# Two stacked recurrences, the second moved from eight slots behind the first to six

### What does this kernel compute?

```python
# layer one, h_t from cond_1024
gate = jax.nn.sigmoid(h @ Wh.T + z_t @ Wz.T + b)
h_new = jnp.tanh(h * leak + gate * z_t)
# layer two, its input x is x + (outputs of layer one), its first state cond_1024 too
next_h = jnp.tanh(xw_t + prev_h @ Wh)          # xw = x @ Wx + b
# the result
x = x + layer_one(cond_1024, x, ...)
x = x + layer_two(x, cond_1024, ...)
```

### What does the change do?

Layer two runs 6 slots behind layer one. The input products of layer one stand in the slots with remainder 0 and 3 by four, those of layer two in those with remainder 1 (one block before and one behind layer two's product) and 2 (two blocks before it, none behind). Layer two's input pieces are rounded and cut in even slots, on ScalarE behind layer one's state, and layer one's pieces in odd slots. The weights of layer two are rounded and cut in slots 1 to 5. The matmuls of zeros are moved. The steps that are done by halves in layer two stay those from 120 on (ALONE).

```diff
-LAG = 8
+LAG = 6
...
-SLOTS0, SLOTS1 = (0, 1), (2, 3)
+SLOTS0, SLOTS1 = (0, 3), (1, 2)
...
-ROUNDS = (0, 1, 2, 1, 1, 1, 1, 1)
-CUTS = ((0, 0), (0, 1), (1, 1), (1, 1), (1, 1), (1, 1), (1, 2), (2, 2))
+ROUNDS = (0, 2, 2, 1, 2, 1)
+CUTS = ((0, 0), (0, 2), (2, 1), (2, 1), (2, 2), (2, 2))
...
-SECOND_FROM = 5
-
-FILL = (0, 0, 2, 3, 0, 0, 3)
-LATE_FILL = {120: 2, 121: 2, 124: 2, 125: 2, 128: 3, 129: 3, 130: 1, 131: 1, 132: 3, 133: 3, 134: 3}
+SECOND_FROM = 3
+
+FILL = (0, 0, 2, 3)
+LATE_FILL = {120: 2, 123: 2, 124: 2, 127: 2, 128: 3, 129: 1, 130: 1, 131: 3, 132: 3}
...
-    ALONE = T - LAG
+    ALONE = T - 8
...
+                elif t % 4 == SLOTS1[0]:
+                    d = t // 4 - 1
+                    if 0 <= d < N1:
+                        lots = [(1, d, 0, range(K))], [(1, d, 1, range(K))]
                 else:
                     d = t // 4 - 1
-                    if 0 < d < N1:
-                        g = 2 * SLOTS1.index(t % 4)
-                        lots = [(1, d, g, range(K))], [(1, d, g + 1, range(K))]
-
-                if t == SECOND_FROM + 2:
-                    lots = [(1, 0, 0, range(K))], [(1, 0, 1, range(K))]
-                if t == LAG:
-                    lots = [(1, 0, 2, range(K)), (1, 0, 3, range(K)), *lots[0]], lots[1]
+                    if 0 <= d < N1:
+                        lots = [(1, d, 2, range(K)), (1, d, 3, range(K))], []
                 yield t, (t if t < T else None), (t - LAG if t >= LAG else None), lots
 
         def pieces_of(at):
 
-            if at % 2 == 0:
-                chunk = at // CHUNK[0] + 2
-                first = [(0, chunk * CHUNK[0] // PIECE + at % CHUNK[0] // PIECE)] if chunk < N0 else []
-                return first + ([(1, 1)] if at == SECOND_FROM + 1 else [])
+            chunk = at // CHUNK[0] + 2
+            if at % 2 and chunk < N0:
+                return [(0, chunk * CHUNK[0] // PIECE + at % CHUNK[0] // PIECE)]
+            return []
+
+        def second_pieces_of(at):
             if at == SECOND_FROM:
                 return [(1, 0)]
-            return [(1, (at - 3) // 2)] if SECOND_FROM < at <= T + 1 else []
+            return [(1, (at - 2) // 2)] if at % 2 == 0 and SECOND_FROM < at <= T else []
...
+                for piece in second_pieces_of(at):
+                    round_piece(*piece)
                 for n in second_pieces(ROUNDS, at):
...
-                for piece in pieces_of(at):
+                for piece in (*pieces_of(at), *second_pieces_of(at)):
                     cut_piece(*piece)
```

More of the change, by code:

```diff
@@ L71, in cond_recurrences @@
     N0, N1 = T // CHUNK[0], T // CHUNK[1]
-    assert T % CHUNK[0] == 0 and x.shape[0] == P and K == 4 and LAG % 4 == 0
+    assert T % CHUNK[0] == 0 and x.shape[0] == P and K == 4 and LAG == 6
     HALVES = (range(K // 2), range(K // 2, K))
@@ L490, in _ @@
                 if at in LATE_FILL:
-                    spare_bank = acc0_bank[0][0] if at < T else acc1_bank[0]
-                    if at < T:
+                    spare_bank = acc0_bank[0][0] if at < T - 3 else acc1_bank[0]
+                    if at < T - 3:
                         pe.wait_ge(z_made[0], nth(0, ALONE - 1))
```

### Where does the old version spend its time?

One profiled execution on the slowest core, in us unless ns is written; L12 is line 12 of the kernel. 1 busy time (PEld: TensorE's weight loads), 2 busy tenths in 40 slices (PEclk: granted clock), 3 DMA queues, 4 the chain that ended last, 5 costly groups with the idle time before them and its releaser, 6 DMA issues.

```text
span 356.6 us, 23466 instructions; the slowest of 8 cores (350.9 to 356.6 us)
## 1 busy us (share of the span) xinstructions
PE 339.2 (95%) x10082; PEld 317.5 (89%) x10082; DVE 261.3 (73%) x1283; ACT 239.5 (67%) x1178; POOL 116.8 (33%) x330
## 2 busy tenths in 40 slices
PE   6967789999999999999999999999999999999996
PEld 2546658999999999999999999999999999999974
DVE  3573888998897977777777777777777777677743
ACT  2241665776777777777777777777777777767742
POOL 2000221333333333333333333333333333333311
PEclk9676856999999999999999999999999999999999
DMA  7994000000000000010000010000000010001000
GB/s 149 329 292 179 2 3 5 4 33 8 4 33 6 35 4 34 5 35 5 34 6 33 6 35 4 34 6 11 27 6 33 5 35 6 33 5 36 4 33 32
DMA packets 5432, 14.12 MB, mean 40 GB/s; under 512 B 720, under 2 KB 976, under 8 KB 5328
## 3 DMA queue, kind: packets, MB, share of 16 engines
q1 hardware_dynamic: 5328, 12.62, 11.3%
HBM read 8.43 MB, written 4.19 MB: 35 GB/s over the span
## 4 chain that ended last, share of the span: by engine, by line
PE 87%; DVE 6%; DMA 2%; ACT 2%; issue 2%; SPq 0%; POOLq 0%; POOL 0%; ACTq 0%; DVEq 0%
PE acc L384 29%; PE acc L374 26%; PE acc L354 16%; PE acc L356 8%; PE acc L350 3%; DMA w_in<-wz 2%; PE acc L314 1%; PE acc L498 1%; PE acc L302 1%; DVE x_peak_parts L656 1%; DVE z L762 1%; DVE arg L775 1%; DVE h_parts L783 1%; DVE w_lo_rec L721 1%; ACT gate L561 1%
## 5 line engine op out<-in xcount | busy, mean ns | idle before, releaser
L762 DVE TENSOR_REDUCE z<-acc 128x32 f32<-128x64 f32 (+1 forms) x389 | 94.3, 244 | 67.8 <-PE acc L384 46.9
L354 PE MATMUL acc<-x_parts,w_hi_in 128*128 128x128 f16 (+1 forms) x768 | 120.9, 244 | 0.0
L374 PE MATMUL acc<-h_parts,w_in 128*128 128x16 f16 x2816 | 110.4, 169 | 0.9 <-ACT h_parts L602 0.6
L356 PE MATMUL acc<-x_parts,w_lo_in 128*128 128x64 f16 (+1 forms) x768 | 110.8, 206 | 0.0
L384 PE MATMUL acc<-h_parts,w_in 128*128 128x32 f16 x2816 | 107.6, 176 | 0.3
L883 POOL TENSOR_TENSOR x_leaked<-h,leak 128x64 f32<-128x64 f32 x127 | 42.7, 336 | 190.1 <-DVE h_parts L783 190.1
L374 PEld LDWEIGHTS acc<-h_parts,w_in 128*128 128x128 f16 x2816 | 92.8, 96 | 5.5 <-ACT h_parts L602 3.3
L384 PEld LDWEIGHTS acc<-h_parts,w_in 128*128 128x128 f16 x2816 | 89.6, 96 | 0.8 <-DVE h_parts L783 0.3
L354 PEld LDWEIGHTS acc<-x_parts,w_hi_in 128*128 128x128 f16 x768 | 71.6, 99 | 2.9
L356 PEld LDWEIGHTS acc<-x_parts,w_lo_in 128*128 128x128 f16 x768 | 71.8, 100 | 0.0
L561 ACT ACTIVATE gate<-z 128x32 f32<-128x32 f32 x256 | 51.0, 201 | 26.9 <-DVE z L762 11.4
(11 more groups left out here) (91 smaller groups left out, 287.7 us busy)
## 6 DMA issues: line engine op xcount, KB each, us to landing
out<-outs SPq DMA_DIRECT2D x15, 256.0 KB, 2.2
x_in<-x SPq DMA_DIRECT2D x5, 512.0 KB, 16.6
w_rec<-wh SPq DMA_DIRECT2D x4, 512.0 KB, 11.3
x_in<-x SPq DMA_DIRECT2D x6, 256.0 KB, 9.4
w_in<-wz SPq DMA_DIRECT2D x2, 512.0 KB, 6.2
w_in<-wx SPq DMA_DIRECT2D x2, 512.0 KB, 10.1
out<-outs SPq DMA_DIRECT2D x1, 192.0 KB, 2.7
out<-outs SPq DMA_DIRECT2D x1, 64.0 KB, 1.6
```

The lines of the kernel that those rows point to most:

```text
L354: nc.tensor.matmul(acc, w_hi[layer][W_IN][:, k, cols], x_parts[:, :, :, k, :], start=False, stop=False, skip_group_check=True)
L356: mm = nc.tensor.matmul(acc[:, 0], w_lo[layer][W_IN][:, k, cols], x_parts[:, 0, :, k, :], start=False, stop=False, skip_group_check=True)
L374: mm = nc.tensor.matmul(acc[:, 0, at, :], w_rec(layer, step, 1)[:, k, g * P:(g + 1) * P], h_parts[layer][:, k, 0, :], start=first and step ...
L762: nc.vector.tensor_reduce(z[layer][:, of(ks), :], acc(chunk), AXIS.X, ALU.add).then_inc(z_made[layer], 1)
```

### How long did it take before?

| what | value |
|---|---|
| time, median of 3 runs | 358.49 us (356.97 to 359.08) |
| span of the profiled execution, core 5 | 356.6 us (its cores: 350.9 to 356.6) |
| TensorE matmul busy | 339.2 us (95%) |
| VectorE busy | 261.3 us (73%) |
| ScalarE busy | 239.5 us (67%) |
| TensorE busy from 200 to 280 us, granted clock | 80.00 of 80 us, 1.00 |
| TensorE busy from 48 to 60 us, granted clock | 10.54 of 12 us, 0.52 |
| VectorE busy from 40 to 48 and from 48 to 60 us | 6.60 of 8 us, 10.33 of 12 us |
| layer one's product, from its first matmul to the next work | 150.28 to 151.09 us |
| layer two's product in the same slot | 151.45 to 152.25 us |
| layer one's product of step 127 begins | 337.44 us |

### What did the forecast say?

TensorE was taken to bound the kernel where the change acts, issuing matmuls back to back in steady slots of about 2.36 us; 358.5 + 8.7 (gap) + 0.8 (start) - 3.3 (end) = 364.7 us, range 359.0 to 368.0.

### What happened to the run time?

Change in run time: +2.0%.

The kernel takes 365.22 us (median of 4 runs, 364.53 to 365.54) against 358.33 us before: 1.0199 times as long, 95% interval 1.0175 to 1.0224. By the two medians that is 6.9 us slower.

The account below looks back on a forecast made before the run.

Parts of the forecast that it names:

- The gap: Slots with remainder 2 by four: TensorE stands still 0.28 us before layer one's high products, 31 slots, 8.7 us lost.
- Where the way begins: VectorE's sum for layer two, then layer one's cut, before layer one's high products: only 0.09 us spare before the change.
- The start: Slot 6 begins 5.6 us before slot 8, against 2.5 us of exposed weight cuts and 3.9 us of products: 0.8 us lost.
- The end: Two slots of 1.67 us in which layer two runs alone go: 3.3 us gained.
- The sum: Whole kernel: 358.5 + 8.7 + 0.8 - 3.3 = 364.7 us.
- The other side: Rival: emptied place behind layer two's product costs nothing, low part cut sooner, 356.0 us; faster by over 0.5% given 0.13.

### Why was the prediction right?

The forecast was 364.7 us against 358.5, that is 6.2 us slower; 365.22 us was measured, 6.9 us slower than the kernel before. The main cause of the slowdown is that in every fourth slot both of layer two's input products moved ahead of its recurrent product, so that layer one's high products wait for VectorE. It cost 8.7 us between steps 9 and 120 of layer one, which took 270.89 us instead of 262.17. It is shown from both sides: with this regrouping alone put into the old kernel, layer two still eight slots behind, the kernel took 369.92 us and the same stretch grew by 9.0 us; in the changed kernel, with layer one's cut taken ahead of layer two's sum in these slots and one rounding moved behind the sigmoids on ScalarE, the time was 355.19 us and the stretch was 0.2 us longer than in the old kernel.

Point by point:

- *The gap.* The forecast was that the low products alone would cover the way of VectorE's sum and cut, and that TensorE would stand still for 0.28 us in each of 31 slots, 8.7 us. The reason is order: VectorE works its queue front to back, and its cut for layer one stands behind its sum for layer two, although the cut's own operand is there. In the changed kernel the cut began 0.79 us behind the start of the high part it needs (152.25 to 153.04); with the cut put first it began 0.25 us behind it (151.06 to 151.31), and the sum followed at 151.64. (The Trainium skill, page "PSUM — Partial Sum Buffer", section "Engine vs sequencer instructions", calls the queues of ScalarE, VectorE and GpSimd strictly first in, first out, and says that TensorE's matmuls go in program order; the traces here agree, by the times just given.) The gap itself measured 0.32 us (0.63 us from low to high products against 0.31), and the stretch with 28 such slots grew by 0.31 us for each; with the 0.6 us that the slots behind step 120 grew, that is 9.3 us against the 8.7 forecast. The step was right and the size an eighth small: the time from the start of the cut to the high products had been taken as 0.19 us, half of the pair's 0.28 us and 0.05 us for the signal, and is 0.24 us (153.04 to 153.28).
- *Where the way begins.* The sum starts 0.19 us after TensorE has gone on to other work (152.65 to 152.84 in the changed kernel, 152.25 to 152.44 in the old one); input products used to hide this too. Counted from the last of the sixteen matmuls, which are issued in 0.40 us, it is some 0.21 us. (The Trainium skill, page "TensorE: Matmul & The Clock Gate", section "Single matmul latency", gives (398 + N)/2.4 ns for one bf16 matmul at the high clock, an estimate of 179 ns for 32 columns. The trace's 0.21 us, in float16 and up to the start of the sum, is 0.03 us more.)
- *The start.* It was to lose 0.8 us: 5.6 us gained by two slots fewer, against 2.5 us of weight cuts exposed and 3.9 us of products. Together with the gap of slot 6 that makes 1.1 us, and from step 1 to step 9 the median over the cores is 1.1 us longer (24.54 to 25.61 us; the cores of the changed kernel lie between 24.55 and 26.92). On the profiled cores the parts can be read: slot 6 began 16.27 us behind step 1 instead of 13.96, so 2.3 us were exposed; and from the first slot of both layers to step 9 it took 9.60 us instead of 5.12, 4.5 us more against 3.9 and the gap of 0.3. No run changed this stretch alone.
- *The end.* Two slots of 1.67 us, 3.3 us, were to go. From the first slot of layer two alone to the end it was 3.0 us.
- *The sum.* The stretches as measured add up to 7.4 us, while the spans differ by 6.1 and the medians by 6.9. The rest lies before step 1, which begins up to 5 us sooner on one core than on another in either kernel. That the sum came within 0.7 us of the medians is in part luck.
- *The other side.* The named rival was that the emptied place costs nothing and leaves 356.0 us. It was wrong for the changed kernel. Its figure for what the six slots are worth without the gap, 2.5 us, is borne out within the noise: with the gap and the wait behind it removed the kernel took 355.19 us, 3.3 us (95% interval 1.0 to 3.5) under the old one measured beside it, though it also has two edits that the old one lacks.

What the prediction did not see is that the gap hid a second wait. Closing the gap alone gave back only 5.9 us (359.28 us), because layer two's product comes later in its slot, and ScalarE has layer two's tanh, its high part and a rounding ahead of layer one's next sigmoid: that sigmoid began 0.55 us behind the start of its sum. It made no difference to the forecast time, since with the gap open it began after 0.25 us, but it would have to a forecast of the repair.

### What carries over to other kernels?

Where two recurrences take turns on one engine, the independent work behind each product is what the other engines' answers are hidden under: moving it to the other side of the product leaves the sum of the work as it is and can open a gap. Before such a move, add up the way from the last product to the operand that the next one needs, in the order in which the serving engine takes its instructions, and compare it with what is left to cover it; here 0.3 us in every fourth slot of 128 outweighed two slots saved. And a gap may shelter the next wait: after closing one, read the following engine's queue before booking the whole gain.

### What did the runs show of the hardware that was not expected?

- TensorE's waits as listed are a lower bound: 4.6 us for 24 waits, 0.19 us each, where the start times show 0.32 us each. The difference is put down to the ends of the matmuls ahead, which are modelled.
- With layer one's cut first in every slot of the old kernel, no instruction was added and the kernel lost 12 us (370.52 us): about 0.1 us per slot. In the slot looked at, the sum of layer two started 0.5 us later and the sigmoid stood behind its tanh and high part in ScalarE's queue; that this is the cause was not tested.
- In the old kernel with the regrouping alone, the granted clock share fell to 0.55 from 353 to 356 us, where layer two runs alone. TensorE had been busy for 2.28 of the 3 us before. Five of the eight cores show such a fall there (0.57 to 0.81 from 352 to 356 us) and three kept 1.00, though TensorE had been busy for 4.98 to 5.04 of the 6 us before on all eight; the old kernel, unchanged, kept 1.00 in the same slots on all eight. There is one trace of each, so how often it falls stays open.
